# Four edits to a graph network kernel: products for weight sums, order of one stage, place of the self-loop sums, group hand-overs

### What is the reference?

```python
# third layer, messages of an edge, summed by destination
m00 = w00 * x0e * sh0
m11 = w11 * einsum('euc,ec->eu', x1e, sh1) / SQ3
m01 = w01[:, :, None] * x0e[:, :, None] * sh1[:, None, :]
m10 = w10[:, :, None] * x1e * sh0[:, :, None]
sums = segment_sum(concatenate([m00, m11, m01, m10]), edge_dst, n)
...
# fourth layer: input part, weights of time, then gat_conv twice
h = relu(x @ ip_w1 + ip_b1); h = layer_norm(h); h = h @ ip_w2 + ip_b2
tw = clip(tanh(relu(layer_norm(edge_time * ta_w1 + ta_b1)) @ ta_w2 + ta_b2), -3, 3)
def gat_conv(x, src, dst, edge_attr, ...):
    loop_attr = segment_sum(edge_attr, dst, n) / maximum(deg, 1.0)[:, None]   # self-loops
    ...
    alpha = leaky_relu(a_src[src] + a_dst[dst] + a_edge, 0.2)
    alpha = exp(alpha - segment_max(alpha, dst, n)[dst])
    s = segment_sum(alpha, dst, n)
    alpha = alpha / (s[dst] + 1e-16)
    return segment_sum(alpha[:, :, None] * h[src], dst, n).reshape(n, H) + bias
```

### Which lines change?

- In the messages stage TensorE does `tw_third` ahead of `by_dest` in a step, and VectorE's `tw_copy` moves from the start of a step, three groups behind, into `messages`, two groups behind.
- `run_ae`, the stores that belong to it and the gather of its 25 columns move from the first attention convolution to the input part.
- The running sums of the attention weights, their store and the gather of 25 columns (`sseg`) go, in both convolutions; instead each item of `weighted_pass` has a second product with the same one-hot matrix, 4 columns wide, whose sums stand in the last bank of PSUM.
- In `weighted_pass` VectorE waits for each group instead of each second one, and weighs a group one step after its one-hot matrices instead of two; the loads of rows wait for the stores of one slot instead of four.

```diff
 ZMAX_AT = (316, 292)
-SEG_AFTER, PROB_AFTER, SSEG_AFTER = 8, 60, 60
+SEG_AFTER, PROB_AFTER = 8, 60
 BIG = 1e30
...
         acc1 = ps[:, P:NP + P]
+        weight_sums = ps[:, 7 * 512 + 4:7 * 512 + 4 + 4 * BUCKETS]
         flag = sb("flag", [1, 1], I32)
...
         run8_d = dram("run8_d", [EP, 8])
-        run4_d = [dram(f"run4_{i}", [EP, 4]) for i in range(4)]
+        run4_d = [dram(f"run4_{i}", [EP, 4]) for i in range(2)]
         p_d = [dram(f"p_{i}", [EP, 4]) for i in range(2)]
...
             pool.wait_ge(S("scan_loads"), 64)
+            pool.wait_ge(S("run8_out"), 16)
+            node_gather(aeloop8, run8_d, "aeloop_rows", 8)
             for g in range(2):
...
                 gather_tiles(g, 0, at)
-                if g == 0:
-                    pool.wait_ge(S("run8_out"), 16)
-                    node_gather(aeloop8, run8_d, "aeloop_rows", 8)
                 pool.wait_ge(S("runmax_out"), 16 * (g + 1))
-                node_gather(zmax, run4_d[2 * g], "zmax_rows", 4)
+                node_gather(zmax, run4_d[g], "zmax_rows", 4)
                 gather_tiles(g, at, at + SEG_AFTER)
...
                            item_i[:, IBLK + c:IBLK + c + 1], "prob_rows")
-                gather_tiles(g, at, at + SSEG_AFTER)
-                at += SSEG_AFTER
-                pool.wait_ge(S("runsum_out"), 16 * (g + 1))
-                node_gather(sseg, run4_d[2 * g + 1], "sseg_rows", 4)
                 gather_tiles(g, at, TQUADS * GROUP)
...
             def weighted_pass(m):
                 clear()
+                pe.matmul(ps[:, 7 * 512:7 * 512 + P], zeros[:], zeros[:], start=True, stop=False,
+                          skip_group_check=True)
                 with pe.Fori(0, TURNS) as i:
...
                         def product(place, u):
-                            return pe.matmul(ps[:, bass.ds(place, P)], hot[:, u * P:(u + 1) * P],
-                                             rows[:, u * P:(u + 1) * P], start=False, stop=False, skip_group_check=True)
+                            pe.matmul(ps[:, bass.ds(place * P, P)], hot[:, u * P:(u + 1) * P],
+                                      rows[:, u * P:(u + 1) * P], start=False, stop=False, skip_group_check=True)
+                            return pe.matmul(ps[:, bass.ds(place * 4 + 7 * 512, 4)], hot[:, u * P:(u + 1) * P],
+                                             pT[:, bass.ds(i * (RING * 4) + u * 4, 4)], start=False, stop=False,
+                                             skip_group_check=True)
...
                             for u in range(g * GROUP, (g + 1) * GROUP):
-                                last = product(one_bucket * P, u)
+                                last = product(one_bucket, u)
                             last.then_inc(S("item_done"), GROUP)
...
                                 b = pe.value_load(bk_row[0:1, bass.ds(i * RING + u, 1)], min_val=0, max_val=BUCKETS - 1)
-                                product(b * P + P, u).then_inc(S("item_done"), 1)
+                                product(b + 1, u).then_inc(S("item_done"), 1)
             def count_edges():
...
             pe.sem_inc(S("tw3"), 2)
-            parts = [(hidden, 0), (lambda i, k, g: tw_first(i, k, g, True), 0), (edge_w, 1), (tw_second, 1), (by_dest, 3),
-                     (tw_third, 2)]
+            parts = [(hidden, 0), (lambda i, k, g: tw_first(i, k, g, True), 0), (edge_w, 1), (tw_second, 1),
+                     (tw_third, 2), (by_dest, 3)]
             for g in range(QUADS):
...
                     group_step(i, g, parts)
-            parts[-1] = (lambda i, k, g: tw_third(i, k, g, 2 if g == 2 else 1), 2)
+            parts[-2] = (lambda i, k, g: tw_third(i, k, g, 2 if g == 2 else 1), 2)
             for g in range(3):
...
             dense([(w["ipw1b"], G[5])], "lin")
+            small_turn(1, 8)
             pe.wait_ge(S("ip_hid"), 2)
...
                 find_sources(g)
-                if g == 0:
-                    small_turn(1, 8)
-                small_turn(2 + 3 * g, 4)
-                small_turn(3 + 3 * g, 8)
-                small_turn(4 + 3 * g, 4)
+                small_turn(2 + 2 * g, 4)
+                small_turn(3 + 2 * g, 8)
                 pe.wait_ge(S("prob_rows"), 16 * IBLK * (g + 1))
...
+            act.wait_ge(S("run8"), 1)
+            act.dma_start(seg_d.rearrange("(p j) h -> p (j h)", p=P), fillw).then_inc(S("seg_zeroed"), 16)
             act.wait_ge(S("lin"), 7)
...
             nc.scalar.activation(G[1], acc, ACT.Relu, bias=v["ipb1b"]).then_inc(S("ip_hid"), 1)
+            act.wait_ge(S("run8"), 2)
+            act.dma_start(run8_d.rearrange("(p j) h -> p (j h)", p=P), fillw).then_inc(S("run8_out"), 16)
             norm([(G[0], G[2]), (G[1], G[3])], 4)
...
                               z[:, 0:ZCOLS * 4]).then_inc(S("z_out"), 16)
-                if g == 0:
-                    act.wait_ge(S("run8"), 1)
-                    act.dma_start(seg_d.rearrange("(p j) h -> p (j h)", p=P), fillw).then_inc(S("seg_zeroed"), 16)
                 act.wait_ge(S("z_out"), 16 * (g + 1))
...
                 act.dma_start(z, z_d.rearrange("(p j) h -> p (j h)", p=P)).then_inc(S("scan_in"), 16)
-                if g == 0:
-                    act.wait_ge(S("run8"), 2)
-                    act.dma_start(run8_d.rearrange("(p j) h -> p (j h)", p=P), fillw).then_inc(S("run8_out"), 16)
                 act.wait_ge(S("runmax"), g + 1)
-                act.dma_start(run4_d[2 * g].rearrange("(p j) h -> p (j h)", p=P), run).then_inc(S("runmax_out"), 16)
+                act.dma_start(run4_d[g].rearrange("(p j) h -> p (j h)", p=P), run).then_inc(S("runmax_out"), 16)
                 act.wait_ge(S("am"), 2 * g + 2)
...
                 act.dma_start(p_d[g].rearrange("(p j) h -> p (j h)", p=P), z).then_inc(S("p_out"), 16)
-                act.wait_ge(S("runsum"), g + 1)
-                act.dma_start(run4_d[2 * g + 1].rearrange("(p j) h -> p (j h)", p=P), run).then_inc(S("runsum_out"), 16)
                 def load_rows(i, q, tiles_done):
-                    for slot in range(4):
-                        hold(act, S(f"tile_out{slot}"), tiles_done(slot))
+                    hold(act, S(f"tile_out{q}"), tiles_done)
                     k = i * QUADS + q
...
                     for q in range(QUADS):
-                        load_rows(i, q, lambda slot: i * 16 + tiles_out(g, slot, 1 if slot <= q else 0))
+                        load_rows(i, q, i * 16 + tiles_out(g, q, 1))
                 for i in range(TQUADS // 4, TURNS):
                     for q in range(QUADS):
-                        load_rows(i, q, lambda slot: tiles_out(g, slot, (min(i * QUADS + q, TQUADS - 1) - slot) // 4 + 1))
+                        load_rows(i, q, tiles_out(g, q, (min(i * QUADS + q, TQUADS - 1) - q) // 4 + 1))
                 norm([(G[0], G[2])], 6 + g)
...
             def weighted_pass(n, m):
                 def heads(i, k, g):
-                    if g % 2 == 0:
-
-                        hold(dve, S("item_done"), i * RING + (m * ITEMS_RUN + g * GROUP + HALF))
...
+                    hold(dve, S("item_done"), i * RING + (m * ITEMS_RUN + g * GROUP + GROUP))
                     group_heads(k, g)
                 def weigh(i, k, g):
...
-                parts = [(heads, 0), (weigh, 2)]
+                parts = [(heads, 0), (weigh, 1)]
                 for g in range(QUADS):
...
                         group_step(i, g, parts)
-                for g in range(2):
-                    group_step(TURNS, g, parts[1:])
+                group_step(TURNS, 0, parts[1:])
                 passed(m)
             def norm(xs, n, ready=None):
...
+            def tw_copy(i, k, g):
+                dve.wait_ge(S("tw3"), k + 3)
+                if g == 0:
...
+                    dve.wait_ge(S("ae_out"), i * 16 + 16)
+                vec.tensor_copy(ae_ring[:, g * GROUP * 8:(g + 1) * GROUP * 8],
+                                tw1_ps[:, 0:GROUP * 8]).then_inc(S("tw_copied"), 1)
...
             def messages(i, k, g, between=lambda j: None):
...
                                   ALU.add).then_inc(S("prod"), 1)
+                vec.tensor_tensor(m10, y1, vectors(w10), ALU.mult)
+                tw_copy(i, k, g)
                 between(2)
-                vec.tensor_tensor(m10, y1, vectors(w10), ALU.mult)
                 between(3)
...
-            def tw_copy(i, k, g):
-                dve.wait_ge(S("tw3"), k + 3)
-                if g == 0:
-
-                    dve.wait_ge(S("ae_out"), i * 16 + 16)
-                vec.tensor_copy(ae_ring[:, g * GROUP * 8:(g + 1) * GROUP * 8],
-                                tw1_ps[:, 0:GROUP * 8]).then_inc(S("tw_copied"), 1)
-
             dve.sem_inc(S("msg"), 2)
...
             dve.sem_inc(S("tw_copied"), 3)
-            parts = [(tw_copy, 3), (tw_relu, 0), (messages, 2), (add_up, 4), (heads, 0)]
-            full = [(tw_copy, 3), (tw_relu, 0), (messages_and_sums, 2), (heads, 0)]
```

(17 more changed lines are left out.)

### Where does the old version spend its time?

One profiled execution on the slowest core, in us unless ns is written; L12 is line 12 of the kernel. 1 busy time (PEld: TensorE's weight loads), 2 busy tenths in 40 slices (PEclk: granted clock), 3 DMA queues, 4 the chain that ended last, 5 costly groups with the idle time before them and its releaser, 6 DMA issues.

```text
span 5445.1 us, 95296 instructions
## 1 busy us (share of the span) xinstructions
PE 3550.3 (65%) x22609; PEld 2710.4 (50%) x22610; DVE 3039.5 (56%) x7006; ACT 965.7 (18%) x1878; POOL 2852.1 (52%) x2908
## 2 busy tenths in 40 slices
PE   0666799998899999999765500466656540266655
PEld 0555445554666776767555500355555540255544
DVE  4999502021677777777359943344446972444434
ACT  0344300010344444444112100000002210000001
POOL 2000132000677777776027777777743777777770
PEclk9899899998899999999776655566666665565656
DMA  2200011001222222222025542566652553556661
GB/s 56 26 0 0 18 53 44 1 1 38 76 68 68 69 71 69 69 69 63 28 43 106 105 154 79 165 177 189 196 140 61 106 118 97 154 162 194 194 181 52
DMA packets 562065, 484.59 MB, mean 89 GB/s; under 512 B 192481, under 2 KB 468841, under 8 KB 559260
## 3 DMA queue, kind: packets, MB, share of 16 engines
q0 software_dynamic: 86864, 172.48, 13.2%
q1 hardware_dynamic: 395884, 172.96, 11.9%
q10 hardware_dynamic: 79200, 137.73, 8.1%
HBM read 337.28 MB, written 145.62 MB: 89 GB/s over the span
## 4 chain that ended last, share of the span: by engine, by line
POOL 30%; PE 26%; issue 18%; DVE 13%; DVEq 4%; DMA 3%; ACT 2%; SPq 1%; POOLq 0%; ACTq 0%; PEldq 0%
POOL mem L592 27%; PE ps L826 9%; PE ps L816 3%; POOL gat L592 2%; PE ps L712 2%; DVE mem L1715 2%; DVEq L1748 2%; DVE rings L1588 2%; PE ps L1008 1%; PE ps L990 1%; DVE rings L1516 1%; PE ps L741 1%; PE ps L735 1%; DMA mem<-tab,srcI 1%; PE ps L747 1%
## 5 line engine op out<-in xcount | busy, mean ns | idle before, releaser
L592 POOL DMA_INDIRECT mem<-tab,srcI x1616 | 1651.2, 1022 | 856.5 <-issue 485.5
L786 PE MATMUL ps<-rings 128*128 128x128 f32 x3328 | 769.0, 403 | 451.8 <-DVE rings L1603 385.0
L592 POOL DMA_INDIRECT rings<-tab,srcI x832 | 861.7, 1036 | 381.2 <-issue 238.6
L786 PEld LDWEIGHTS ps<-rings 128*128 128x128 f32 x3328 | 661.3, 295 | 559.5 <-issue 559.3
L1588 DVE TENSOR_TENSOR rings<-iota,dloc 128x512 f32<-128x512 f32 x624 | 428.2, 687 | 652.7 <-PE ps L786 636.2
L826 PE MATMUL ps<-mem 128*128 128x512 fp8e4 (+1 forms) x2450 | 485.5, 361 | 24.3 <-ACT mem L1203 15.4
L816 PE MATMUL ps<-rings,mem 128*128 128x128 bf16 x4160 | 317.8, 237 | 157.6 <-DVE rings L1516 121.5
L990 PE MATMUL ps<-mem,rings 128*128 128x256 f32 x1664 | 417.5, 396 | 0.7 <-DVE mem L1730 0.7
L990 PEld LDWEIGHTS ps<-mem,rings 128*128 128x128 f32 x1664 | 336.4, 202 | 150.3 <-issue 111.2
L816 PEld LDWEIGHTS ps<-rings,mem 128*128 128x128 bf16 x4160 | 270.1, 107 | 205.3 <-DVE rings L1516 187.0
L826 PEld LDWEIGHTS ps<-mem 128*128 128x128 bf16 x2450 | 227.5, 99 | 277.8 <-issue 21.8
(11 more groups left out here) (309 smaller groups left out, 5198.1 us busy)
## 6 DMA issues: line engine op xcount, KB each, us to landing
rows_d<-mem SPq DMA_DIRECT2D x404, 256.0 KB
rings<-rows_d ACTq DMA_DIRECT2D x376, 256.0 KB
mem<-tab,srcI POOLq DMA_INDIRECT x1616
mem<-ea_d SPq DMA_DIRECT2D x188, 90.0 KB
rings<-tab,srcI POOLq DMA_INDIRECT x832
rings<-rows_d ACTq DMA_DIRECT2D x160, 64.0 KB
run<-mem ACTq DMA_DIRECT2D x4, 1612.0 KB, 6.6
mem<-seg_d ACTq DMA_DIRECT2D x2, 3224.0 KB, 11.4
```

The source lines that it names most:

```text
L592: pool.indirect_dma_start(dst, None, table, bass.IndirectOffsetOnAxis(index, 0)).then_inc(S(sem), 16)
L786: return pe.matmul(ps[:, bass.ds(place, P)], hot[:, u * P:(u + 1) * P], rows[:, u * P:(u + 1) * P], start=False, stop=False, skip_group_ch ...
```

### How fast was the old version?

| | |
|---|---|
| time, median of 3 runs | 5450.8 us (5436.33 to 5451.45) |
| time of the profiled execution | 5446.93 us |
| its span | 5445.1 us |
| PE, PEld busy | 3550.3 us (65%), 2710.4 us (50%) |
| DVE busy | 3039.5 us (56%) |
| ACT busy | 965.7 us (18%) |
| POOL busy | 2852.1 us (52%) |
| chain that ended last | POOL 30%, PE 26%, issue 18%, DVE 13% |

### Did it help?

Slower: a run takes 1.6% more time than it did.

The changed kernel takes 5530.7 us (5529.1 to 5538.9, 4 runs) against 5450.0 us before: ratio 1.0157, interval 1.0138 to 1.0176. It is slower, and lies outside the forecast range of 5260 to 5425 us. The span of its profiled execution is 5529.9 us, 84.8 us longer.

A forecast was written before the change was run, and what follows sets the result against it. TensorE was to limit the messages stage and GpSimd's gathers the weighted passes, if the clock recovered: 5451 - 55 - 48 - 41 = 5307 us, at the low clock about 5420. Leaning to the first gave 5325 us, range 5260 to 5425.

The forecast's parts named there:

- The clock in the weighted passes: Weighted passes: steady TensorE work brings the clock from near 0.6 back to 0.95, so a group costs 2.2 us.
- The price of a narrow record at the low clock: Weighted passes at clock 0.6: a narrow product takes 0.14 us beside 0.23 for the wide, 3.0 us a group.
- the low-clock case: Weighted passes with the clock at 0.6: TensorE needs 620 us, the layers gain nothing, kernel about 5420 us.
- strongest way to slower: Weighted passes: doubled, register-addressed products at 3.4 us a group, 707 us a pass, about 5580 us; slower had chance 0.10.
- Messages stage: Messages stage: TensorE's wait for VectorE's copy goes, 0.27 of 0.38 us for each of 208 groups, 55 us saved.
- Self-loop sums: Sums moved ahead of a norm add about 24 us; 25 gathers leaving the first attention layer save 31 to 33 us.
- Hand-overs by single groups: Weighted passes: handing over single groups removes TensorE's idle time waiting for VectorE, 107.8 of 300 us.
- The gathers removed in the passes: Weighted passes: in each layer GpSimd loses another 25 gathers, 31 us, and some 10 us of tail.
- a clock that recovers: High-clock case: clock back at 0.95 in the weighted passes, which follow GpSimd; kernel 5307 us.

### Why was the prediction wrong?

The change lost time because each item of the two weighted passes got a second product of 4 columns, with a full load of 128x128 f32 weights, and because TensorE then stood at a granted clock of 0.50, its lower level of 1.2 GHz, for the whole 721 us of each pass, though it was 99% busy. The profile shows each f32 product as two records, and at that level a record, wide or narrow, takes 0.21 us, a group of four items 3.47 us (721 us by 208 groups), and the passes grew from 596 and 625 to 721 us each. The same kernel without the narrow products, and with the running sums of before in their place, took 5358.3 us, 172 us less. With the second product widened from 4 to 128 columns, the same number of instructions and the same weight loads, it took 5288.4 us, 242 us less, at a clock of 0.85 in the passes (that kernel does not compute the weight sums).

**The clock in the weighted passes: the step that failed.** The prediction said that steady work of TensorE would bring the clock back from 0.6 to the 0.95 of the messages stage, so that a group costs 2.2 us and the pass follows GpSimd's gathers. TensorE's work became steady (715 of 721 us busy) and the clock fell, from 0.63 and 0.61 to 0.50. How busy the engine is does not tell the stages apart: in the messages stage it is busy for 1080 of 1120 us, with records of 8 columns among others of 128, 256 and 512, and is granted 0.99. Four kernels that differ in the second product (and, the wide ones, in one more product that clears PSUM) separate the causes: with 4 columns at the computed and at a fixed address they took 5531 and 5521 us at 0.50, with 128 columns at a fixed and at the computed address 5288 and 5286 us at 0.84 to 0.87. The width changes the clock here, the address does not. The Trainium skill, in "TensorE: Matmul & The Clock Gate", section "Why this matters for your kernels", advises continuous TensorE work as the way to full speed. The traces do not agree: by that rule these passes would be at the upper level, and they stood at 0.50 with TensorE busy for 715 of 721 us, while with the wide product it was busy for 463 of 576 us and was granted 0.85. The measurement decides.

**The price of a narrow record at the low clock.** It was put at 0.14 us, which made 3.0 us a group and about 5420 us for the case in which the clock stays low. It was 0.21 us, the same as for 128 columns: weight loads were busy for 712 of 721 us, and one started every 0.213 us whatever the columns of its product. The price came from a row of the messages stage (98.3 us for 824 records of 8 columns, 0.12 us each at a clock of 0.95); scaled to the clock of 0.6 that it was meant for, that is 0.19 us, and to 0.50 it is 0.23, not 0.14. With 0.21 the low-clock case comes to 8 x (0.21 + 0.21) = 3.4 us a group, the number that the prediction gave only to its strongest way to slower (5580 us, at a chance of 0.10). That way named TensorE's queue, which computes an address for each narrow product, as a second reason, and the queue had next to no part: with the address arithmetic taken out the kernel still took 5521 us.

**Messages stage: right in kind, too small.** 55 us were forecast from the wait for VectorE's copy, and 101 us came. The idle time of TensorE fell from 98 to 41 us (1221 - 1123, 1120 - 1080), 58 us, close to the forecast. The other 43 us are busy time, at a clock of 0.99 instead of 0.94, a term that the sum lacked. With this edit alone the kernel took 5357.1 us, and the stage 1124 us at the same 0.99.

**Self-loop sums.** Moving them ahead of a layer norm of the input part was to cost 24 us and cost 21 (21 to 29 in the other kernels that have this edit). Taking 25 gathers from GpSimd's queue was to give 31 us, and the stretch before the first pass became 51 us shorter, from 646 to 595 us. With the new order of the messages stage alone it was 641 us, and with the narrow products taken out and the running sums put back 601 us, so about 5 us belong to neither and 6 us to the running sums that VectorE no longer makes there. That leaves 40 us where 31 were forecast; the other 9 are open.

**Hand-overs by single groups.** They were to remove TensorE's waits for VectorE, in a pass in which TensorE was idle for 108 of 300 us, and they do: with narrow products and pair hand-overs the kernel took 5963.8 us, 433 us more. But without narrow products there is nothing to gain, for the passes follow GpSimd: in every kernel without narrow products they end 21 to 27 us after its last gather. The kernel with single-group hand-overs, self-loop sums moved and running sums as before took 5358.3 us, with passes of 609 and 643 us; the one with the old hand-overs and the new order of the messages stage alone took 5357.1 us, with passes of 595 and 627. The prediction took GpSimd's pace as given, and it is not: a gather in the passes takes 1.00 us on average before and 1.04 to 1.05 us in the kernels with single-group hand-overs. With the hand-overs alone put back in the changed kernel it went from 1.04 to 0.96 us. By what the hand-overs slow the gathers was not tested.

**The gathers removed in the passes.** Without the 25 gathers of the weight sums, GpSimd's last gather in the changed kernel came at 3884 and 5304 us, and TensorE ended at 4053 and 5438 us: 169 and 134 us later. What GpSimd saved was off the path. It was forecast at 31 us a pass and 10 us of tail. With the 128-column product, where TensorE keeps up, the passes took 576 and 606 us, 20 us less than before and not 41: the gathers that are left became slower, and the tail behind the last one stayed at 23 to 26 us.

**Luck in the sum.** For a clock that recovers, the prediction came to 5307 us, and the kernel with the 128-column product, whose clock did mostly recover, took 5288.4. That is close in part by luck: its passes gave 40 us where 82 were counted, and its messages stage (91 instead of 55 us) and the stretch before the first pass (51 instead of 31) made up for it.

### What carries over to other kernels?

Price a matmul of a few columns by its weight load, at the clock of the stage where it will run, and not by its columns: one more product with the same f32 weights cost as much as the main one. Do not infer the granted clock of a new mix of products from how busy TensorE will be: here it was 99% busy at 0.50 with the narrow products and 80% busy at 0.85 with wide ones, and the kernel with more work in each product was the faster one. Whether a wide product that also gives the right weight sums would keep that gain was not run. When a change takes idle time from one engine, check the others' pace in that stage first, for here the idle time of TensorE was free until the narrow products used it up and more.

### What did the runs show of the hardware?

- A TensorE busy for 99% of 721 us with alternating records of 128 and 4 columns is granted 0.50 throughout; with 128 and 128 columns it is granted 0.85 to 0.90 in stretches of 200 us, even though it is idle 14 to 17% of the time there.
- A record with 128x128 f32 weights takes 0.21 us at a granted clock of 0.50, with 4 columns and with 128. At 1.00 one with 128 columns starts every 0.11 us, and in the messages stage, at 0.99, one with 8 columns does so as well (by busy time it is 0.12 us). So its time goes with the granted clock, and fewer than 128 columns saved nothing.
- In the messages stage TensorE waited for VectorE to copy out the one PSUM bank of the weight terms. With that wait gone it was granted 0.99 instead of 0.94, and its busy time fell by 43 us beside the 58 us of idle time.
- The mean time of one of GpSimd's row gathers changes with how VectorE and TensorE hand over groups: 1.04 us with single groups and 0.96 us with pairs, in two kernels that differ in nothing else.
